# A graph layer with GRU update and two norms: VectorE computes the variances one place earlier in its round

## The diff under test

VectorE's call of `variances` in its round moves from behind `reset(t, 1)` and `low_x(t.at(1), 1)` to in front of both. The instruction, its waits and its semaphore stay the same.

```diff
                 if live(peeled, 2):
                     scale(t.at(-2), 1, ROWS)
+                if peeled is None or 2 <= peeled < blocks + 3:
+                    variances(t, peeled)
                 if live(peeled, 0):
                     reset(t, 1)
                 if live(peeled, -1):
                     low_x(t.at(1), 1)
-                if peeled is None or 2 <= peeled < blocks + 3:
-                    variances(t, peeled)
 
                 if live(peeled, 1):
                     update(t.at(-1))
```

## The computation

```python
gi = agg @ w_ih.T + b_ih                  # agg: mean of the messages of a node
gh = x @ w_hh.T + b_hh
i_r, i_z, i_n = jnp.split(gi, 3, axis=-1)
h_r, h_z, h_n = jnp.split(gh, 3, axis=-1)
r = jax.nn.sigmoid(i_r + h_r)
z = jax.nn.sigmoid(i_z + h_z)
n = jnp.tanh(i_n + r * h_n)
x_new = (1.0 - z) * n + z * x
mu = jnp.mean(x_new, axis=-1, keepdims=True)
var = jnp.var(x_new, axis=-1, keepdims=True)
layer = gamma * (x_new - mu) / jnp.sqrt(var + 1e-05) + beta
out = _layernorm(x + layer, axis=-1)
```

## The kernel as it stood

| | |
|---|---|
| median of 3 runs | 2528.03 us (2526.09 to 2528.79) |
| profiled execution, its own time | 2529.93 us |
| its span in the profile | 2528.1 us |
| mean granted TensorE clock | 0.968 of full speed |
| busy share of the span | PE 84%, DVE 76%, POOL 59%, ACT 56% |

### Its profile

How to read it: one execution, slowest core, us unless ns; L and a number is a source line. 1 busy time by engine, 2 the same in 40 slices (tenths; PEclk the granted TensorE clock), 3 DMA queues, 4 the chain that set the end, 5 groups by cost and what they waited for, 6 DMA issues and landing times. The chain is left out here.

```text
span 2528.1 us, 48435 instructions
## 1 busy us (share of the span) xinstructions
PE 2136.1 (84%) x13972; PEld 1822.5 (72%) x13972; DVE 1910.7 (76%) x5083; ACT 1419.2 (56%) x3398; POOL 1493.8 (59%) x1048
## 2 busy tenths in 40 slices
PE   4567679999999999999675888888888888888883
PEld 2244458998999999898564777777777777777773
DVE  5987765565566556565332999999999999999997
ACT  1044433333333333333211788888888888888887
POOL 1022244777777777777542666666666666666665
PEclk9999989999999999999887999999999999999997
DMA  8999999777777777777667999999999999999994
GB/s 324 393 393 395 395 391 321 139 144 135 139 142 142 137 139 141 140 136 138 120 100 222 290 319 315 322 307 324 310 324 309 322 314 318 318 312 324 309 324 124
DMA packets 210725, 645.53 MB, mean 255 GB/s; under 512 B 19760, under 2 KB 72242, under 8 KB 198190
## 3 DMA queue, kind: packets, MB, share of 16 engines
q1 hardware_dynamic: 149570, 465.43, 47.3%
q0 software_dynamic: 61120, 179.69, 39.5%
HBM read 310.86 MB, written 282.80 MB: 235 GB/s over the span
## 5 line engine op out<-in xcount | busy, mean ns | idle before, releaser
L404 POOL DMA_INDIRECT xe<-in_x_dram,gidx x392 | 392.4, 1001 | 165.4 <-issue 140.1
L1060 POOL TENSOR_TENSOR new<-x_in,cand 128x1024 f32<-128x1024 f32 x98 | 231.7, 2364 | 351.2 <-ACT cand L1101 351.2
L416 POOL DMA_INDIRECT sums<-total,sidx x196 | 313.4, 1599 | 159.6 <-DMA sums<-total,sidx 66.7
L518 ACT ACTIVATE sig<-hid_ps 128x512 f32<-128x512 f32 x98 | 58.6, 598 | 548.5 <-PE hid_ps L680 548.5
L1183 PE MATMUL nrz_ps<-hh_lo,nxt_hi 128*128 128x512 f32 x784 | 310.8, 396 | 0.0
L1183 PE MATMUL nrz_ps<-hh_hi,nxt_lo 128*128 128x512 f32 x784 | 310.6, 396 | 0.0
L1183 PE MATMUL nrz_ps<-hh_hi,nxt_hi 128*128 128x512 f32 x784 | 310.0, 395 | 0.0
L873 DVE SCALAR_TENSOR_TENSOR hid<-hid_ps,inv,sig 128x256 f32<-128x256 f32 x196 | 85.8, 479 | 218.7 <-ACT sig L518 218.7
L1224 DVE TENSOR_TENSOR rz<-nrz_ps,g_in 128x1024 f32<-128x1024 f32 x196 | 238.1, 1215 | 7.1 <-PE h_ps L1184 7.1
L1064 POOL TENSOR_TENSOR new<-new,rz 128x1024 f32<-128x1024 f32 x98 | 236.9, 2417 | 7.7
L1110 ACT ACTIVATE squares<-new,less 128x256 f32<-128x256 f32 x392 | 194.9, 499 | 69.1 <-DVE less L1243 69.1
(11 more groups left out here) (176 smaller groups left out, 6978.5 us busy)
## 6 DMA issues: line engine op xcount, KB each, us to landing
sums<-fill SPq DMA_DIRECT2D x131, 1152.0 KB, 5.8
g_in<-sums SPq DMA_DIRECT2D x97, 1536.0 KB, 8.9
x_beta<-beta_b SPq DMA_DIRECT2D x98, 512.0 KB, 5.4
x_in<-in_x_dram SPq DMA_DIRECT2D x97, 512.0 KB, 5.9
x_beta<-in_x_dram POOLq DMA_DIRECT2D x97, 512.0 KB, 5.9
out_dram<-result SPq DMA_DIRECT2D x97, 512.0 KB, 3.0
xe<-in_x_dram,gidx POOLq DMA_INDIRECT x392, 3.7
sums<-total,sidx POOLq DMA_INDIRECT x196, 6.0
```

The source lines that it names most:

```text
L404: pool.indirect_dma_start(out=xe[:, t.slot4, j, :], out_offset=None, in_=x[:, :], in_offset=bass.IndirectOffsetOnAxis(ap=gidx[:, t.slot4, ...
L416: pool.indirect_dma_start(out=sums[:, :], in_=total[:, t.total_slot, tile, :], in_offset=None, out_offset=bass.IndirectOffsetOnAxis(ap=sid ...
L1060: pool.tensor_tensor(new[:, t.slot], x_in[:, t.slot4], cand[:, t.slot], ALU.subtract).then_inc(diff_set, 1)
```

## Timing with the edit

The edit cost 1.1% of the run time.

The changed kernel takes 2555.47 us (median of 5 runs, 2554.07 to 2560.3) against 2528.03 us: a ratio of 1.0112 (95% interval 1.0098 to 1.0125). It became slower by 27 us, where 28 us faster was forecast. The span of the profiled execution is 2552.4 us.

What follows compares the result with a forecast made beforehand. VectorE was taken to bound the round of about 11.6 us; its gap of 0.305 us over 98 rounds gives 30 us, reduced a little to 28 us for the DMA: 2500 us, 8 times in 10 between 2491 and 2515.

Steps and rivals of the forecast that it cites:

- the variances should bring no new wait: VectorE, in front of the second reset: the 0.16 us variances find their last input ready by 1904.19, so no added wait.
- They are then written by about 1905.4, before the product ends: VectorE's moved variances: written before GpSimd's second product ends at 1906.17, so the root starts near 1906.22, 0.4 us earlier.
- Reset and low half move back by less than 0.1 us: VectorE, behind the moved variances: both instructions start less than 0.1 us later, while the update behind them keeps its start.
- The gap before the shift: VectorE's idle time before the shift that reads the root: gained, 0.305 us in each of 98 rounds, 30 us.
- The DMA as a brake: Behind VectorE's gap: DMA busy share 0.98 leaves about 0.25 us of an 11.6 us round, so some gain may stay there.
- The way named for a slower time: Second reset pushed back, TensorE gets its PSUM bank late: about 0.1 us more a round, near 2538 us; slower 0.03.

## Review

### Why the prediction was wrong

**The main cause.** The moved instruction was held by GpSimd. The variances are one small VectorE instruction, 128x8 values, that reads and writes SBUF only. With the change, VectorE reaches them about 0.9 us before the end of GpSimd's second 128x1024 instruction, a product. They then took 0.90 us instead of 0.16 and ended 0.02 to 0.04 us after the product in each of 75 rounds. This costs 0.77 us of VectorE, the engine that bounds the round, against 0.40 us gained where VectorE used to wait for GpSimd's `root`; with the small steps it leaves +0.30 us in each of 98 rounds, 29 us by the profile's rounds and 27 us by the runs.

Two kernels that differ in one operand show the cause. Both have the variances at the new place with the same waits, but take the epsilon as a second tensor. With the epsilon in PSUM the instruction took 0.15 us and the kernel 2483.81 us, 44 us faster than before. With the epsilon in SBUF it took 0.89 us and the kernel 2562.06 us.

The Trainium skill's page "SBUF — State Buffer", section "SBUF: two separate sides", states that VectorE's second SBUF port pair is GpSimd's only one and goes to one of them for a whole instruction, and that VectorE asks for it in a two-port mode, or with two SBUF inputs against a GpSimd instruction that reads SBUF. The 0.89 us of the two-input form and the 0.15 us with a PSUM operand agree with that. The 0.90 us of the single-source form agrees if that form ran in a two-port mode, which no row here shows.

**The step that failed: "the variances should bring no new wait".** I looked for semaphores only. By those the step was right: the sums of squares that they read were there 0.97 us before the variances started (1901.50 and 1902.47). In the kernel before, a spare instruction of the same form was put in front of the second reset (`reset(t, 1)`); it waited for nothing and read a private tile. It was held there as well, for 0.90 us, and that kernel took 2604.58 us. What held both was another engine's running instruction, and that shows as a long busy time, not as idle time with a releaser.

**"They are then written by about 1905.4, before the product ends" and "Reset and low half move back by less than 0.1 us".** Reset and low half are the two VectorE instructions that the variances were moved in front of. Both statements followed from the failed step. The variances were written behind the product, and the second reset, which comes next on VectorE, moved back by about 0.8 us.

**The gap before the shift.** The forecast gain was VectorE's idle time in front of the shift, the instruction that reads what `root` wrote: 0.305 us in each of 98 rounds, 30 us. The mechanism was right: the gap closed, the root starts 0.11 us after the product instead of 0.61 at the median, and VectorE no longer waits for it. The size was too small. I took the 0.305 us that the profile calls idle. VectorE's step from the instruction ahead of the shift (L1243) to the shift shrank from 0.475 to 0.08 us, which is 0.40, because the shift can start 0.08 us after L1243 starts while idle time counts from L1243's end, 0.17 us after its start. Where the variances are not held, with the epsilon in PSUM, the place is worth 0.47 us a round (11.59 to 11.12), the rest being steps of at most 0.04 us.

**The DMA as a brake.** I took off 2 us because the DMA's busy share was already 0.98. Not borne out: with the epsilon in PSUM the DMA share stood at 1.00 to 1.01 in rounds of 11.12 us, and of all waits from 1500 to 2400 us one of 0.2 us was for a transfer. The bytes per second rose from 319 to 330 GB/s. The busy time that was to stay the same shrank, from 11.4 us a round (0.98 of 11.59) to 11.1 or 11.2 (1.00 to 1.01 of 11.12).

**The way named for a slower time.** I had the reset pushed back and TensorE getting its PSUM bank late, for 0.1 us a round and 2538 us. The reset was pushed back, but VectorE itself lost the time. In the chain that ended last in the changed kernel, by share of the span, TensorE has 1%:

```profile
DVE 27%; issue 10%; ACT 8%; PE 1%; DVEq 1%; POOL 0%; ACTq 0%; DMA 0%; POOLq 0%
```

The lower mean clock (0.946 against 0.968) is no cause either: mean rounds of the changed kernel are 11.89 us from 1500 to 1600 us, at a granted clock of 1.00, and 11.89 us from 2000 to 2100 us, at 0.93.

### What to carry to other kernels

Before a VectorE instruction is moved, look at what GpSimd runs at the new place, not only at the semaphores. In this kernel an instruction of 128x8 with all its tensors in SBUF, placed beside a 128x1024 GpSimd product, was held to the product's end, and one operand in PSUM took the hold away. In the kernel before, every VectorE instruction beside GpSimd's two 128x1024 instructions names a PSUM tile (`nrz_ps`, `h_ps`, `turn_ps`, `rows_ps`); such a pattern in a timeline is a hint that the overlap has never been tried with anything else. Whether GpSimd's first 128x1024 instruction, the subtraction, holds VectorE too was not tried.

### What the runs showed of the hardware that I had not expected

GpSimd's instruction did not hold VectorE whenever it was running. In the kernel before, the root, a power of 128x8 values, occupies GpSimd for 1.77 us. VectorE's L1243, a single-source instruction in SBUF, runs while it does in 96 of 98 rounds:

```profile
L1243 DVE TENSOR_SCALAR less<-sum x98: 169/169/172, 1387.3 to 2509.7; 128x4 f32<-128x4 f32 x98
```

It took its 0.17 us each time, never more than 0.172. In the changed kernel L1238, which has two SBUF inputs, starts about 1 us into the root (1903.44 to 1905.09 in the round shown) and ends before it:

```profile
1904.48 0.41 DVE L1238 SCALAR_TENSOR_TENSOR new<-new,cand 128x256 f32<-128x256 f32 x1
```

It took 0.41 us in all 95 rounds in which it lies inside the root, no longer than elsewhere (0.41 to 0.42). So beside the 128x1024 product SBUF instructions were held to the end, and beside the 128x8 power they were not. The Trainium skill's page "SBUF — State Buffer" speaks in its section "SBUF: two separate sides" of a whole instruction, and by that rule L1238 would have been held to the root's end; the measurement decides. Why the root differs (its size, its operation, or a recorded span longer than its reads and writes) was not tried.

There is a third case between the two. With the epsilon in PSUM, the instruction of L1243 (L1247 there) falls beside GpSimd's issue of a DMA, which occupies GpSimd for 0.88 us (`x_beta<-in_x_dram`). From 1500 to 2400 us it mostly took longer than its 0.17 us, but was not held to the end of the issue:

```profile
L1247 DVE TENSOR_SCALAR less<-sum x81: 169/265/298, 1509.7 to 2399.7; 128x4 f32<-128x4 f32 x81
```
